# Four edits in a graph kernel: a halved first load, sixteen identities on VectorE, a first MLP weight in rounded products, and six split blocks in two superchunks

### What is the reference?

```python
h = relu(layernorm(x));  x = x + (adj.T @ h) / adj.sum(axis=0)[:, None]        # first pass: the message
h = relu(layernorm(x));  x = x + relu(D1 @ (adj + I) @ D1 @ h @ W1)            # conv1, D1 from row sums of adj + I
h = relu(layernorm(x));  x = x + relu(D2 @ (adj + I) @ D2 @ (h @ W2.T + b2))   # conv2
h = relu(layernorm(x));  u, v = h, None
for _ in range(3):                                                             # five of these six products are needed
    v = mlp(adj @ u, uv weights)     # three layers: leaky_relu(y @ W + b, 0.01)
    u = mlp(adj @ v, vu weights)
x = x + v
```

### What was edited?

- The first piece of `adj` is fetched in two halves, issued by SyncE behind the first two loads of `x` instead of by ScalarE; the products on its first four blocks wait for the first half only.
- In conv2 the identities of superchunks two and three (counted from zero) are added by VectorE, three pieces ahead.
- The first weight of the first MLP is split, and its product takes three rounded products instead of one float32 product; ScalarE copies the sums a second time in rounded form, and VectorE makes their `lo`. `rows_lo` has a buffer for each half.
- In superchunks one and two of the first pass (counted from zero) six blocks of a piece are split instead of four. VectorE subtracts 768 columns and adds up 384; GpSimd adds up the other 384 columns of every piece.

```diff
+DIAG_AHEAD = 3
+WIDE_SPLIT = 6
+OWN_SUMS = 3
+WIDER = (1, 2)
...
+        def split_blocks(s):
+            return WIDE_SPLIT if s in WIDER else SPLIT
...
# SyncE
             load_x(eng, 0, 0, 1)
             load_x(eng, 0, 1)
+            for h in range(2):
+                eng.dma_start(ring[:, 0, h * BANK:(h + 1) * BANK], adj[0:P, h * BANK:(h + 1) * BANK])\
+                   .then_inc(first_landed if h == 0 else ring_landed[0], 16)
...
+                    if (n - RING) // KT in WIDER:
+                        eng.wait_ge(other_added, other_count(n - RING))
# ScalarE
-            eng.dma_start(ring[:, 0, :], adj[0:P, 0:WIDE]).then_inc(ring_landed[0], 16)
...
+            def copy_sums(h, G, s):
+                eng.wait_ge(pieces_used, (G + 1) * PER)
+                for to in (cols, rows_hi):
+                    op = eng.activation(to[:, h, :, :].rearrange("p q f -> p (q f)"), acc(s % 2, h), ACT.Copy)
+                op.then_inc(acc_copied, 1)
# VectorE, first pass
-                    piece = ring[:, n % RING, 0:SPLIT_COLS]
+                    width = split_blocks(s) * P
+                    own = (OWN_SUMS if s in WIDER else SPLIT) * P
+                    piece, added = ring[:, n % RING, 0:own], piece_sum(s)[:, 0:own]
...
+                        eng.tensor_tensor(added, added, piece, ALU.add).then_inc(piece_added, 1)
...
+                    eng.tensor_tensor(lo[:, k % LO, 0:width], ring[:, n % RING, 0:width],
+                                      hi[:, k % HI, 0:width].bitcast(F32), ALU.subtract).then_inc(sub_ready, 1)
# VectorE, conv2
+                    if p == 2 and s >= 2 and k + DIAG_AHEAD in diagonal(s):
+                        add_identity(p, k + DIAG_AHEAD)
# VectorE, first MLP
+            def split_sums(h, G, s):
...
+                eng.tensor_tensor(rows_lo[:, h, :, :], cols[:, h, :, :], rows_hi[:, h, :, :].bitcast(F32), ALU.subtract)\
+                   .then_inc(sums_split[h], 1)
# GpSimd, first pass
+            def add_other_columns(s, k):
+                n = s * KT + k
+                part = slice(OWN_SUMS * P, WIDE_SPLIT * P)
+                added, piece = piece_sum(s)[:, part], ring[:, n % RING, part]
+                eng.wait_ge(ring_landed[n % RING], 16 * (n // RING + 1))
+                if k == 1:
+                    eng.wait_ge(ring_landed[(n - 1) % RING], 16 * ((n - 1) // RING + 1))
+                    eng.tensor_tensor(added, ring[:, (n - 1) % RING, part], piece, ALU.add).then_inc(other_added, 1)
+                else:
+                    eng.wait_ge(other_added, other_count(n) - 1)
+                    eng.tensor_tensor(added, added, piece, ALU.add).then_inc(other_added, 1)
+            for s in WIDER:
+                G = s - 1
+                for k in range(1, KT):
+                    add_other_columns(s, k)
+                    if k == 13:
+                        inv_root(0, norm_turn(G), rstd[:, 0, :])
+                    if k == 19:
+                        inv_root(1, norm_turn(G), rstd[:, 1, :])
# TensorE, first pass
-                    for j in range(0 if n < MIDWAY else SPLIT, 2 * TH):
+                    for j in range(0 if n < MIDWAY else split_blocks(s), 2 * TH):
...
+                        for w in (b, a):
+                            for summed, c, d in split_parts(s):      # 512 columns, and 256 more in WIDER
+                                eng.matmul(summed, w[:, k, :], hi[:, k % HI, c:d], start=w is b and (first or n == MIDWAY),
+                                           stop=False, skip_group_check=True)
                         eng.wait_ge(sub_ready, n - MIDWAY + 1)
+                        for summed, c, d in split_parts(s):
+                            op = eng.matmul(summed, a[:, k, :], lo[:, k % LO, c:d], start=False, stop=last,
+                                            skip_group_check=True)
# TensorE, first MLP
-                eng.matmul(tail(h), mw[:, 0, :], cols[:, h, :, :].rearrange("p q f -> p (q f)"),
-                           start=True, stop=True).then_inc(first_done[h], 1)
+                eng.wait_ge(sums_split[h], mlp_turn(G) + 1)
+                eng.matmul(tail(h), mw_lo[:, 4, :], high, start=True, stop=False)
+                eng.matmul(tail(h), mw_hi[:, 4, :], high, start=False, stop=False)
+                eng.matmul(tail(h), mw_hi[:, 4, :], rows_lo[:, h, :, :].rearrange("p q f -> p (q f)"),
+                           start=False, stop=True).then_inc(first_done[h], 1)
```

More of the change, by code:

```diff
@@ L31 @@
 MIDWAY = KT // 2
+DIAG_AHEAD = 3
 X_BEHIND = (1, 4, 7, 9, 12, 15, 18)
-SPLIT_COLS = SPLIT * P
+WIDE_SPLIT = 6
+OWN_SUMS = 3
+WIDER = (1, 2)
 LN_EPS = 1e-5
@@ L74, in build @@
         mw = sb("mw", [P, 4, P])
-        mw_hi = sb("mw_hi", [P, 4, P], F32R)
-        mw_lo = sb("mw_lo", [P, 4, P], F32R)
+        mw_hi = sb("mw_hi", [P, 5, P], F32R)
+        mw_lo = sb("mw_lo", [P, 5, P], F32R)
         rows_hi = sb("rows_hi", [P, 2, TH, P], F32R)
-        rows_lo = sb("rows_lo", [P, TH, P], F32R)
+        rows_lo = sb("rows_lo", [P, 2, TH, P], F32R)
         mb = sb("mb", [P, 6])
@@ L110, in nodes, with strided_sums, split_parts @@
             return ps[:, at + a:at + b]
[L112 to L123, removed]
+        def split_blocks(s):
+            return WIDE_SPLIT if s in WIDER else SPLIT
+        def strided_sums(s, a, b):
+            at = s % 2 * 4 * BANK
+            return ps[:, at + a * NODE:at + b * NODE].rearrange("p (q f) -> p q f", f=NODE)[:, :, P]
+        def split_parts(s):
+            at = s % 2 * 4 * BANK
+            if s == 0:
+                return [(ps[:, 6 * BANK:7 * BANK], 0, BANK)]
+            if s not in WIDER:
+                return [(ps[:, at:at + BANK], 0, BANK)]
+            return [(ps[:, at:at + BANK], 0, BANK), (ps[:, at + BANK:at + BANK + 2 * P], BANK, WIDE_SPLIT * P)]
         def split_turned(s, q):
-            at = (s % 2 * 4 + 1) * BANK
-            return ps[:, at + q * P:at + (q + 1) * P]
+            bank = s % 2 * 4
+            at = (bank + 1) * BANK + q * P if s not in WIDER else                 (bank + 2) * BANK + q * P if q < TH else (bank + 1) * BANK + (q - TH + 2) * P
+            return ps[:, at:at + P]
         def split_sum(s, q):
-            return nodes(s, SPLIT, P + 1 + q, P + 2 + q)
+            return nodes(s, split_blocks(s), P + 1 + q, P + 2 + q)
         def tail(h, q=None):
@@ L138, in piece_sum, with other_count @@
         def piece_sum(s):
-            to = cols[:, 1, 0:SPLIT, :] if s == SC - 1 else h_next[:, KT // 2 + (s - 1) * TH:KT // 2 + (s - 1) * TH + SPLIT, :]
+            to = (h_next[:, TH:TH + SPLIT, :], h_next[:, 2 * TH:2 * TH + WIDE_SPLIT, :],
+                  h_next[:, 4 * TH:4 * TH + WIDE_SPLIT, :],
+                  rows[:, 0, 0:SPLIT, :])[s]
             return to.rearrange("p q f -> p (q f)")
+        def other_count(n):
+            return (n // KT - 1) * (KT - 1) + max(n % KT, 1)
         x_landed = sems("x_landed", HALVES)
@@ L157, in build @@
         piece_added = sem("piece_added")
+        other_added = sem("other_added")
         split_copied = sem("split_copied")
@@ L163, in build @@
         rows_split = [sems(f"rows{i}_split", 2) for i in (1, 2)]
+        sums_split = sems("sums_split", 2)
+        first_landed = sem("first_landed")
         ring_landed = sems("ring_landed", RING)
@@ L430, in sum_rows @@
                     n = G * PER + k
+                    if n == 0:
+                        eng.wait_ge(first_landed, 16)
                     eng.wait_ge(ring_landed[n % RING], 16 * (n // RING + 1))
@@ L455, in copy_split @@
                 eng.wait_ge(pieces_used, (G + 1) * PER)
-                eng.activation(cols[:, 0, 0:SPLIT, :].rearrange("p q f -> p (q f)"), split_acc(s), ACT.Copy)\
-                   .then_inc(split_copied, 1)
+                for summed, a, b in split_parts(s):
+                    op = eng.activation(cols[:, :, :, :].rearrange("p h q f -> p (h q f)")[:, a:b], summed, ACT.Copy)
+                op.then_inc(split_copied, 1)
             def copy_acc(h, G, s):
@@ L563, in mlp_first @@
             def mlp_first(*more):
-                return lambda G, s: slots([(3, 3, copy_acc), (6, 7, biased(0, 0, weighed=False)), (10, 13, biased(1, 0)),
-                                           (16, 19, biased(2, 0)), *more], G, s)
+                return lambda G, s: slots([(3, 4, copy_sums), (7, 8, biased(0, 0, weighed=False)), (11, 13, biased(1, 0)),
+                                           (16, 18, biased(2, 0)), *more], G, s)
             def conv(d_inv, direct, *more):
@@ L577, in split_weights_hi @@
                 eng.wait_ge(w_landed, 16 * WEIGHT_LOADS)
-                for kind, matrices in ((0, mw[:, 1:3, :]), (1, h_next[:, 0:2, :])):
-                    eng.activation(mw_hi[:, 2 * kind:2 * kind + 2, :], matrices, ACT.Copy).then_inc(mw_split, 1)
+                for at, matrices in ((slice(0, 2), mw[:, 1:3, :]), (slice(2, 4), h_next[:, 0:2, :]), (slice(4, 5), mw[:, 0:1, :])):
```

(118 more changed lines are left out.)

### Where does the old version spend its time?

How to read it: one execution, slowest core, us unless ns; L and a number is a source line. 1 busy time by engine, 2 the same in 40 slices (tenths; PEclk the granted TensorE clock), 3 DMA queues, 4 the chain that set the end, 5 groups by cost and what they waited for, 6 DMA issues and landing times.

```text
span 1565.0 us, 22381 instructions
## 1 busy us (share of the span) xinstructions
PE 1554.3 (99%) x7652; PEld 1307.5 (84%) x7652; DVE 1376.0 (88%) x1714; ACT 1262.9 (81%) x1711; POOL 161.6 (10%) x127
## 2 busy tenths in 40 slices
PE   8999999999999999999999999999999999999999
PEld 8999988888888878888888888888888888888887
DVE  6989899899989999878888889888898888988886
ACT  7868788788888888877878778787787787887775
POOL 2200135131431330000000000000000000000000
PEclk9999999999999999999999999999999999999999
DMA  9999999999999999999999999999999999999993
GB/s 373 391 324 321 319 350 377 352 347 354 346 340 386 355 367 376 373 340 341 332 341 347 349 354 338 357 350 353 349 341 357 355 346 350 345 349 351 374 376 135
DMA packets 156530, 543.15 MB, mean 347 GB/s; under 512 B 17008, under 2 KB 25200, under 8 KB 156416
## 3 DMA queue, kind: packets, MB, share of 16 engines
q1 hardware_dynamic: 152352, 538.90, 94.6%
q10 hardware_dynamic: 3584, 2.23, 0.5%
q0 software_dynamic: 480, 0.59, 0.1%
HBM read 539.56 MB, written 2.10 MB: 346 GB/s over the span
## 4 chain that ended last, share of the span: by engine, by line
PE 96%; DVE 2%; issue 1%; ACT 0%; DMA 0%; POOL 0%; DVEq 0%; ACTq 0%; POOLq 0%
PE ps L1138 25%; PE ps L1131 25%; PE ps L1134 25%; PE ps L1075 8%; PE ps L1218 2%; PE ps L1087 2%; PE ps L1082 2%; DVE lo L768 2%; PE ps L1084 2%; PE ps L1201 1%; PE ps L1199 1%; PE ps L1200 1%; PE ps L1171 0%; PE ps L1191 0%; PE ps L1185 0%
## 5 line engine op out<-in xcount | busy, mean ns | idle before, releaser
L768 DVE TENSOR_TENSOR lo<-ring,hi 128x1024 fp32r<-128x1024 f32 x896 | 1069.3, 1229 | 133.5 <-ACT hi L448 105.1
L448 ACT ACTIVATE hi<-ring 128x1024 fp32r<-128x1024 f32 x896 | 878.7, 1054 | 24.4 <-POOL ring L1003 12.6
L1131 PE MATMUL ps<-hi,h_lo 128*128 128x512 f32 x1784 | 559.9, 395 | 0.2 <-ACT hi L448 0.2
L1138 PE MATMUL ps<-lo,h_hi 128*128 128x512 f32 x1784 | 551.2, 390 | 1.4 <-DVE lo L768 1.1
L1134 PE MATMUL ps<-hi,h_hi 128*128 128x512 f32 x1784 | 550.2, 390 | 0.0
L1138 PEld LDWEIGHTS ps<-lo,h_hi 128*128 128x128 f32 x1784 | 333.6, 188 | 75.4 <-DVE lo L768 6.5
L1134 PEld LDWEIGHTS ps<-hi,h_hi 128*128 128x128 f32 x1784 | 334.9, 188 | 70.5
L1131 PEld LDWEIGHTS ps<-hi,h_lo 128*128 128x128 f32 x1784 | 329.7, 188 | 68.2 <-issue 4.1
L546 ACT ACTIVATE rows<-ps,mb 128x512 f32<-128x512 f32 x114 | 78.6, 690 | 114.0 <-PE ps L1201 55.0
L1075 PEld LDWEIGHTS ps<-h,ring 128*128 128x128 f32 x1152 | 147.5, 194 | 15.6 <-issue 6.2
L1075 PE MATMUL ps<-h,ring 128*128 128x129 f32 x1152 | 148.7, 277 | 6.3 <-ACT h L391 6.3
(11 more groups left out here) (119 smaller groups left out, 738.1 us busy)
## 6 DMA issues: line engine op xcount, KB each, us to landing
ring<-in_adj_t SPq DMA_DIRECT2D x896, 512.0 KB, 5.4
ring<-in_adj SPq DMA_DIRECT2D x127, 512.0 KB, 5.5
xs<-in_x SPq DMA_DIRECT2D x7, 256.0 KB, 10.4
out<-xs ACTq DMA_DIRECT2D x6, 256.0 KB, 7.1
ring<-in_adj ACTq DMA_DIRECT2D x1, 512.0 KB, 3.7
out<-xs SPq DMA_DIRECT2D x1, 256.0 KB, 2.2
xs<-in_x SPq DMA_DIRECT2D x1, 192.0 KB, 3.9
mw<-in_L_gnn_uv_W POOLq DMA_DIRECT2D x3, 64.0 KB, 4.9
```

Source lines behind the costliest of these rows:

```text
L448: eng.activation(hi[:, k % HI, :], piece_source(k, G), ACT.Copy).then_inc(hi_ready, 1)
L768: eng.tensor_tensor(lo[:, k % LO, :], piece_source(k, G), hi[:, k % HI, :].bitcast(F32), ALU.subtract).then_inc(lo_ready, 1)
L1131: eng.matmul(acc(s % 2, h), b[:, k, :], hi[:, k % HI, h * BANK:(h + 1) * BANK], start=first, stop=False)
L1138: op = eng.matmul(acc(s % 2, h), a[:, k, :], lo[:, k % LO, h * BANK:(h + 1) * BANK], start=False, stop=last)
```

### What were the times without the change?

| | |
|---|---|
| median of 3 runs | 1567.4 us (1566.95 to 1567.42) |
| the profiled execution's own time | 1566.8 us |
| its span | 1565.0 us |
| busy: PE, DVE, ACT, POOL | 1554.3, 1376.0, 1262.9, 161.6 us |
| 107 to 154 us (inside the first pass), 47 us: PE, DVE, POOL busy | 47.00, 41.16, 2.82 us |
| first product of the kernel starts at | 6.28 us |
| identity added on GpSimd (L1003), 128x128, x64 | mean 1320 ns, least 454 ns |
| ACT `hi` waits for it | 12.6 us, 11 times |
| PE waits for VectorE's `lo` (L768) | 1.1 us, twice |

### What happened to the run time?

Change in run time: +2.3%.

The changed kernel took 1602.47 us (median of 5 runs, 1602.36 to 1603.7), against 1566.99 us before (5 runs): ratio 1.0227, 95% interval [1.0216, 1.0238]. It is slower by 35.5 us.

A forecast was written before the change was run, and what follows sets the result against it. TensorE was taken to bound the kernel nearly everywhere, but VectorE, held up by GpSimd, the two six-block superchunks of the changed kernel. From 1566.99 us, 40 us more and 3 us back gave 1604 us, range 1580 to 1622.

The forecast's parts named there:

- the price: Six-block superchunks of the first pass: each GpSimd addition of 384 columns holds VectorE up by 0.78 us (0.5 if partly fixed).
- How often it strikes: Six-block superchunks: VectorE needs about 2.15 us a piece, past TensorE's 1.58; about 72 us a superchunk instead of 52.
- What TensorE would have gained: Six-block superchunks: some 0.1 us in each of 64 pieces, 6 to 7 us, less about 1 us for transposes and sums.
- its own wider work: Six-block superchunks: VectorE's instructions of 768 and 384 columns take about 1.37 us a piece, which alone would still fit.
- The small edits: First MLP weight, identities on VectorE and halved first piece: together 3 us back.
- The MLP weight: First MLP: splitting its first weight saves TensorE about 0.2 us in each of eight products, 1.6 us.
- The bound for the identities: conv2: identities on VectorE remove at most the 1.1 us that TensorE waits for lo.
- The halved first piece: Kernel start: fetching the first piece in halves moves the start by less than 1 us.

### Why was the prediction right?

**The main cause.** The changed kernel takes 1602.5 us instead of 1567.0 because GpSimd's additions of 384 columns hold VectorE up. With those additions left out, and with them only the waits for them, it took 1560.8 us: they cost 41.7 us. VectorE's subtractions and additions in the two superchunks were 40.2 us longer with them than without, VectorE became the bound there, and TensorE waited 32.0 us for its `lo` (a piece less its rounded part). With additions of the same size on data outside the ring of loaded pieces, where they hold up no load, the kernel still took 1598.2 us. With all six columns of blocks added up by VectorE it took 1580.3 us, so that more load of VectorE's own costs less than GpSimd's help.

**The trace before had the price.** It was read from a place that the change doesn't touch: while GpSimd added eight identities of 128 columns, VectorE's 512-column instructions started 0.87 us apart instead of 0.61. The prediction scaled the 0.26 us to 384 columns, 0.78 us. Measured: 0.81 us for each instruction of VectorE that was hit.

**How often it strikes was a little overstated.** The prediction had every one of GpSimd's 62 additions strike, 62 x 0.78 = 48.4 us in all, and both superchunks at about 72 us; they took 74.5 and 67.2. In the trace 50 of VectorE's subtractions and additions were lengthened, 0.65 us for each of the 62 additions; with the smaller instructions that were lengthened too (four `shift`, a copy, parts of three others) it is 45.8 us, or 0.74. The two superchunks differ because GpSimd runs ahead of the pieces: in the first it ran 42 instructions and in the second 25 (two inverse roots in each, the rest additions), by the windows of the two, and the first is the longer one.

**What TensorE would have gained was nearly right.** The forecast was 6 to 7 us, less 1 us for more transposes and sums. With GpSimd's additions left out the two superchunks took 49.8 and 50.0 us instead of 52.6 and 52.1, 4.9 us together, a little under it. VectorE was then busy for 48.9 of 49.8 us, so its own wider work just fits, as forecast.

**The small edits were right in sum and not in parts.** Forecast was 3 us for the other three edits together; with four split blocks and these three kept the kernel took 1564.6 us, a gain of 2.5. The MLP weight, whose tail also moved to other slots, gave the 1.6 us that were forecast: the four superchunks in which it is used took 49.4 us each instead of 49.8. The bound for the identities, at most the 1.1 us that TensorE waited for `lo`, was too low: the two superchunks of conv2 whose identities moved to VectorE shrank by 1.9 us in all. So the wait rows of TensorE's products were not the whole of what GpSimd cost there. TensorE's weight loads waited for the same `lo` and stand in rows of their own (6.5 us before, 4.7 us in that run, over the whole kernel); that the rest lies there is not shown. The halved first piece gained nothing: the first product came 0.6 us earlier in the changed kernel (5.69 us for 6.28), but the first superchunk ended 0.8 us later, and 0.5 us later in the run with four blocks, where TensorE, once ahead, waited 0.72 us for VectorE at 38.9 us. What sets VectorE's pace there wasn't tested.

**What was held up, and what wasn't.** Subtraction, addition and `shift`, which read two operands from SBUF, were each held up by 0.81 us, and the message additions with their large operand in PSUM stayed at 338 ns in the mean (339 before). The Trainium skill, "SBUF — State Buffer", section "Who interferes with whom", says that a VectorE instruction with two SBUF inputs contends with a GpSimd instruction that reads SBUF, and that one with at most one SBUF input outside the two-port modes doesn't. The trace agrees on the first, and for the message additions on the second. A copy with one operand in SBUF was held up too, 1.17 us for 0.35; whether it ran in a two-port mode is not shown.

### What carries over to other kernels?

Work handed to an engine that looks idle (GpSimd was busy for 10% of the span) is not free if its instructions hold up those of a busy engine: price it by what the busy engine's instructions lose, which the trace may already show where the two run side by side. Here 384 columns cost VectorE 0.40 us when it added them itself and at least 0.65 us when GpSimd did (the kernel took 1580.3 and 1602.5 us). And before TensorE is made faster in a stage, look how much room the engine that feeds it has: VectorE was busy for 87% of these superchunks before and had 1.0 and 1.5 us left in a superchunk with six split blocks even without GpSimd's additions.

### What did the runs show of the hardware that was not expected?

- A full queue on VectorE can starve GpSimd for a time. In the changed kernel its first addition of 384 columns, whose shortest fellow took 1.00 us, lasted 13.99 us, from 56.45 us on, while VectorE ran two-operand instructions back to back at their undisturbed lengths; it ended just after VectorE had paused for 0.27 us and turned to operands in PSUM. With the additions moved to data outside the ring the first one lasted 11.74 us and ended at the same place, at 70.3 us. From then on VectorE was the one held up, though its queue stayed full; why later additions got in is not shown. "SBUF — State Buffer" of the Trainium skill, in its summary of rules for kernel authors, has the second to issue block until the first finishes; in this trace GpSimd was passed by some twenty of VectorE's instructions, and the measurement decides.
- The delay is GpSimd's and not VectorE's: `shift`, an instruction of 0.15 us, was held up by the same 0.81 us as a subtraction of 768 columns. Between 128 and 384 columns on GpSimd the delay went from 0.26 to 0.81 us, close to in proportion to the columns. GpSimd's busy time by itself is no measure: its inverse roots on 4 columns took 1.29 us (at 102.15 us) and left the subtraction beside them at 0.95 us.
